# Moving the fp32 copy of a recurrent state from a PSUM bank to SBUF

## The chip, the cores and the metric

The kernel runs on one core of one Trainium2 chip. The metric is device time in microseconds (us), smaller is better. A time is that of one whole execution; the profiled execution has a span (first to last instruction of the program) and its own time around it.

## What is computed

A small network over 4 sequences of 1024 tokens with 128 features, in fp32:

```python
x = x + 0.5 * ffn(layernorm(x))            # ternary weights, gelu        ("pre")
x = x + rnn(layernorm(x))                  # h = tanh(Wi x_t + bi + Wh h + bh), 1024 steps
x = x + 0.5 * ffn(layernorm(x))            # the same weights again       ("post")
x = x + 0.5 * double_layernorm(layernorm(x))   # "N1", with gain and bias
x = x + trajectories(layernorm(x))         # differences of neighbours, 64 guides, window of 8
x = x + 0.5 * double_layernorm(layernorm(x))   # "N2"
```

The `rnn` line is a scan: step t needs the state of step t-1, and each step is a 128x128 matrix times four columns (one for each sequence), plus a precomputed input, through tanh. It is the only part that can't be run in parallel over time.

## The kernel before

**Tiles.** 4096 tokens are laid out time-major, so a tile of 128 tokens is 32 time steps of 4 sequences (`STEPS` = 32, `TILES` = 32). Iteration r runs the 32 recurrent steps of tile r, and between them, in slots k = 0 to 31 written out by hand, the work of other tiles: "pre" of tile r+1, "post" and N1 of tile r ("first"), the trajectory part of tile r-1 and N2 of tile r-2 ("traj", "last"). Every engine walks the same slots in the same order in its own in-order queue: on ScalarE and VectorE the recurrent `step` comes ahead of the `fill` of its slot; GpSimd has no recurrent work, only `fill`.

**A recurrent step.** The state is kept as a sum of two fp16 parts, `h_hi` and `h_lo`, so that TensorE can multiply it at 16 bits. PSUM tile `Z` holds the inputs of a tile's 32 steps, and the products are added to it.

1. ScalarE computes tanh of `Z` twice: into `h_hi` (fp16, SBUF, L377) and into `HF` (fp32, L378). The second one raises the semaphore `h`.
2. TensorE multiplies `h_hi` by three bf16 parts of Wh (`high_step`, three matmuls). At the same time VectorE subtracts `h_hi` from `HF` and rounds to fp16: `h_lo` (`step`, L466).
3. TensorE multiplies `h_lo` (`low_step`, one matmul), which raises `z`, for which ScalarE's next step waits.

**HF.** It is a whole PSUM bank, of which 128 columns are used, one set of four per step. The other seven banks are `Z0`, `Z1`, `U0`, `U1`, `T`, `DN` and `A`. At the start of the kernel, ahead of any recurrent step, `HF` also takes one column of sums for the threshold of the second ternary weight (L1013, read at L729).

**GpSimd's work.** All of it reads SBUF and writes SBUF. Wide operations: `g_low` (L302), the fp16 remainder of gelu, 128x256 elements, twice in a row for "pre" (slots 9 and 10) and twice for "post" (18 and 19); `n_xb` and `n_ug` of N2 (L327, L335) and of N1 (L352, L354), and `vn` (L332), each 128x128. Narrow ones: nine powers with one or two columns per tile (`root`, L308). VectorE's operations beside the recurrence include `mwg` (L636), a product of two SBUF columns, and `X` (L625), a sum of two SBUF tiles.

Of the kernel before, what the change touches and what calls it, by code (L numbers as in the profile page):

```python
# [22 lines left out]
P = 128  # L23
# [21 lines left out]
def build(nc, x, wup_t, wdown_t, wi_t, wh_t, b_i, b_h, guides, ln_g, ln_b, ident32, ident16, diag_mask,  # L45
          window_mats, window_eps, out):
    ctx = ExitStack()
    with ctx:  # L48
        def sb(name, shape, dt=fp32):
            return ctx.enter_context(nc.sbuf_tensor(name, shape, dt))  # L50

        def bank(name, dt=fp32):
            return ctx.enter_context(nc.psum_tensor(name, [P, 512], dt))
# [13 lines left out]
        ones32 = sb("ones32", [P, P])  # L67
# [17 lines left out]
        absum = sb("absum", [P, 2])  # L85
        warm = sb("warm", [P, 1])
        thr = sb("thr", [P, 4])
# [11 lines left out]


        h_hi = [sb(f"h_hi{i}", [P, P], fp16) for i in range(2)]
        h_lo = [sb(f"h_lo{i}", [P, P], fp16) for i in range(2)]


# [37 lines left out]


        Z = [bank("Z0"), bank("Z1")]
        HF = bank("HF")
        U = [bank("U0"), bank("U1")]
        T = bank("T")
        DN = bank("DN")
        A = bank("A")


        S = {}
# [219 lines left out]
        def _(act):  # L372
            def step(r, par, k):
# [3 lines left out]
                nc.scalar.activation(h_hi[par][:, cols], Z[par][:, cols], ACT.Tanh)  # L377
                nc.scalar.activation(HF[:, cols], Z[par][:, cols], ACT.Tanh).then_inc(h_ready, 1)  # L378

# [81 lines left out]
        def _(dve):  # L461
            def step(r, par, k):

                cols = slice(BATCH * k, BATCH * k + BATCH)
                dve.wait_ge(h_ready, r * STEPS + (k + 1))
                nc.vector.tensor_tensor(h_lo[par][:, cols], HF[:, cols], h_hi[par][:, cols],  # L466
                                        ALU.subtract).then_inc(hlo_ready, 1)
# [257 lines left out]
            def ternary_weights(w, i):  # L725

                dve.wait_ge(S["thr_sum"], i + 1)
                for sign in (0, 1):
                    nc.vector.tensor_scalar(thr[:, 2 * sign + i:2 * sign + i + 1], (A, HF)[i][:, 0:1],  # L729
                                            (0.5 - sign) / (FF * D), None, ALU.mult).then_inc(S["thr"], 1)  # L730
                dve.wait_ge(S["thr"], 2 * i + 2)
                nc.vector.tensor_scalar(wtmp[:, i, :], w32[:, i, :], thr[:, 2 + i:3 + i], None,
                                        ALU.is_lt).then_inc(S["below"], 1)
                dve.wait_ge(S["below"], i + 1)
                nc.vector.scalar_tensor_tensor(w[:], w32[:, i, :], thr[:, i:i + 1], wtmp[:, i, :], ALU.is_gt,  # L735
                                               ALU.subtract).then_inc(S["tern"], 1)
# [19 lines left out]
            def first_tile(k):  # L756

                if k == 0:
                    dve.wait_ge(S["in_x0"], 16)
                if k == 3:  # L760
                    sum_weights("in_up", 0)
                if k == 5:
                    sum_weights("in_down", 1)
                if k == 7:
                    ternary_weights(up_w, 0)
                if k == 8:
                    ternary_weights(down_w, 1)
                if k == 9:
                    recurrent_weights()
                if k == 16:  # L770
                    dve.wait_ge(S["in_mask"], 16)
# [68 lines left out]
        def _(pe):  # L840
            def mm(dst, stationary, moving, start, stop):
                return nc.tensor.matmul(dst, stationary, moving, start=start, stop=stop, skip_group_check=True)  # L842
# [89 lines left out]
            def fill(r, par, k, only=None):  # L932
# [76 lines left out]
                if isinstance(r, int) and r == -1 and k in (4, 5):  # L1009
                    i = k - 4  # L1010
                    pe.wait_ge(S["ones"], 1)
                    pe.wait_ge(S["abs"], i + 1)
                    mm((A, HF)[i][:, 0:1], ones32[:], absum[:, i:i + 1], True, True).then_inc(S["thr_sum"], 1)  # L1013
                if isinstance(r, int) and r == -1 and k == 5:
                    pe.wait_ge(S["tern"], 1)
                if isinstance(r, int) and r == -1 and k == 9:
# [11 lines left out]
            def iteration(r, par, rnn=True):  # L1028
                for k in range(STEPS):
                    step_needs_h = rnn and not (isinstance(r, int) and r == 0 and k == 0)  # L1030
                    if step_needs_h:
                        high_step(r, par, k)
                    if k:
                        middle(r, par, k - 1)
                    if step_needs_h:
                        low_step(r, par, k)
                    if k:
                        fill(r, par, k - 1)
# [12 lines left out]
            for r, stage, k in after_recurrence():  # L1051
                middle(r, r % 2, k, stage)
                fill(r, r % 2, k, stage)
# [64 lines left out]
```

## Time and profile before

| | |
|---|---|
| median of 3 runs | 793.02 us (792.55 to 793.47) |
| profiled execution, own time | 793.24 us |
| profiled execution, span | 791.4 us |
| TensorE busy | 625.4 us (79% of the span) |
| VectorE busy | 569.7 us (72%) |
| ScalarE busy | 385.4 us (49%) |
| GpSimd busy | 326.3 us (41%) |
| TensorE clock granted | 1.00 throughout |

The busy shares say how much work an engine had, not which of them sets the time. In the rows below a tile's name comes before `<-` and what it is made from after it; `128x4 f16<-128x4 f32` is its shape and type out and in.

### The profile page before, as it was taken

What the parts mean: (1) busy time and instruction counts of PE and PEld (TensorE: products, weight loads), DVE (VectorE), ACT (ScalarE), POOL (GpSimd) and SP (SyncE); (2) the same over time, 40 slices, a digit from 0 to 9 for tenths busy, and PEclk for the clock granted to TensorE, in tenths of its full rate; (3) what the DMA queues carried; (4) which work ended last, traced back from release to release, by engine and by line L of the source; (5) the groups of instructions that cost most, each with busy time, mean ns of one, the idle gap of its engine ahead of it and who ended that gap; (6) DMA issues with size and microseconds to landing.
All of it is one profiled execution on the core that took longest, in us unless ns stands there. A gap on an engine that the chain in (4) does not pass through costs nothing. (4 is left out here: it accounts for less than half of the span.)

```text
span 791.4 us, 22576 instructions
## 1 busy us (share of the span) xinstructions
PE 625.4 (79%) x6082; PEld 389.8 (49%) x6082; DVE 569.7 (72%) x3175; ACT 385.4 (49%) x2626; POOL 326.3 (41%) x595
## 2 busy tenths in 40 slices
PE   2677888888888888888888888888888888888731
PEld 1444555555555555555555555555555555555420
DVE  4445777777777777777777777777777777777665
ACT  1345455555454555545455555454555545455421
POOL 3214344444434444444444444434444444444342
DMA  7000000000000000000000000000000000000000
GB/s 176 2 1 5 4 6 8 9 7 3 7 7 3 7 7 7 7 3 7 4 6 7 7 7 3 7 7 3 7 7 7 7 3 7 3 6 9 8 7 10
DMA packets 15499, 7.99 MB, mean 10 GB/s; under 512 B 1328, under 2 KB 15344, under 8 KB 15472
## 3 DMA queue, kind: packets, MB, share of 16 engines
q1 hardware_dynamic: 15472, 7.67, 3.6%
q8 instruction: 12, 0.20, 0.1%
q14 instruction: 15, 0.12, 0.1%
HBM read 3.47 MB, written 2.10 MB: 7 GB/s over the span
## 5 line engine op out<-in xcount | busy, mean ns | idle before, releaser
L842 PE MATMUL Z<-h_hi,wh_parts 128*128 128x4 f16 x3069 | 248.0, 174 | 117.9 <-ACT HF L378 105.7
L377 ACT ACTIVATE h_hi<-Z 128x4 f16<-128x4 f32 x1024 | 178.3, 174 | 327.2 <-PE Z L842 320.0
L842 PEld LDWEIGHTS Z<-h_hi,wh_parts 128*128 128x128 bf16 x3069 | 163.6, 109 | 316.2 <-ACT HF L378 304.9
L466 DVE TENSOR_TENSOR h_lo<-HF,h_hi 128x4 f16<-128x4 f32 x1024 | 166.3, 162 | 165.7 <-ACT HF L378 143.3
L842 PE MATMUL Z<-h_lo,wh_low 128*128 128x4 f16 x1023 | 190.6, 186 | 0.0
L378 ACT ACTIVATE HF<-Z 128x4 f32<-128x4 f32 x1024 | 172.2, 168 | 0.0
L842 PEld LDWEIGHTS Z<-h_lo,wh_low 128*128 128x128 f16 x1023 | 106.0, 104 | 27.1
L302 POOL TENSOR_TENSOR pre_g_parts<-pre_g,pre_g_parts 128x256 f16<-128x256 f32 x64 | 42.9, 671 | 97.1 <-ACT pre_g L394 95.8
L308 POOL TENSOR_TENSOR n_r<-n_mv,p_mhalf 128x1 f32<-128x1 f32 x64 | 34.6, 541 | 82.7 <-DVE n_mv L486 82.7
L308 POOL TENSOR_TENSOR post_rms<-post_ss,p_half 128x1 f32<-128x1 f32 x32 | 17.5, 546 | 98.1 <-DVE post_junk L513 98.1
L302 POOL TENSOR_TENSOR post_g_parts<-post_g,post_g_parts 128x256 f16<-128x256 f32 x64 | 42.9, 671 | 22.6 <-ACT post_g L394 21.4
L842 PE MATMUL DN<-down_w,pre_g_parts 128*128 128x128 f16 x256 | 43.9, 294 | 7.8 <-POOL pre_g_parts L302 6.6
L308 POOL TENSOR_TENSOR pre_sd<-pre_mv,p_half 128x2 f32<-128x2 f32 x32 | 22.7, 710 | 49.3 <-DVE pre_mv L480 49.3
L842 PE MATMUL DN<-pre_g_parts 128*128 128x256 f16 x128 | 42.5, 387 | 0.0
L842 PE MATMUL DN<-down_w,post_g_parts 128*128 128x128 f16 x256 | 39.6, 291 | 2.3 <-POOL post_g_parts L302 2.3
L842 PE MATMUL DN<-post_g_parts 128*128 128x256 f16 x128 | 37.5, 398 | 0.0
L842 PE MATMUL U<-pre_a_hi,up_w 128*128 128x128 f16 x128 | 33.1, 292 | 1.7 <-DVE up_w L735 1.7
L666 DVE RECIPROCAL rec<-omt 64x64 f32<-64x64 f32 x64 | 34.1, 534 | 0.0
L308 POOL TENSOR_TENSOR pre_rms<-pre_ss,p_half 128x1 f32<-128x1 f32 x32 | 17.5, 546 | 38.4 <-DVE pre_junk L513 38.4
L842 PE MATMUL U<-post_a_hi,up_w 128*128 128x128 f16 x128 | 32.7, 291 | 0.7 <-DVE post_a_lo L495 0.7
L842 PE MATMUL U<-pre_a_lo,up_w 128*128 128x128 f16 x128 | 30.8, 292 | 0.0
L842 PE MATMUL U<-post_a_lo,up_w 128*128 128x128 f16 x128 | 30.8, 291 | 0.0
(185 smaller groups left out, 1260.6 us busy)
## 6 DMA issues: line engine op xcount, KB each, us to landing
result<-X SPq DMA_DIRECT2D x32, 64.0 KB, 1.5
emb_before<-emb SPq DMA_DIRECT2D x32, 62.0 KB
X<-x SPq DMA_DIRECT2D x3, 512.0 KB, 7.0
emb_before<-emb SPq DMA_DIRECT2D x32, 2.0 KB
X<-x SPq DMA_DIRECT2D x1, 448.0 KB, 7.4
w<-w_up_t SPq DMA_DIRECT2D x1, 256.0 KB, 2.8
w<-w_down_t SPq DMA_DIRECT2D x1, 256.0 KB, 3.4
wmats<-window_mats SPq DMA_DIRECT2D x1, 192.0 KB, 4.0
```

The source lines that it names most:

```text
L302: nc.gpsimd.tensor_tensor(f["g_parts"][:, b, 1, :], f["g"][:, half * 256:half * 256 + 256].rearrange("p (b c) -> p b c", b=2), f["g_parts" ...
L308: nc.gpsimd.tensor_tensor(dst, src, exponent, ALU.pow).then_inc(S[made], 1)
L377: nc.scalar.activation(h_hi[par][:, cols], Z[par][:, cols], ACT.Tanh)
L378: nc.scalar.activation(HF[:, cols], Z[par][:, cols], ACT.Tanh).then_inc(h_ready, 1)
L466: nc.vector.tensor_tensor(h_lo[par][:, cols], HF[:, cols], h_hi[par][:, cols], ALU.subtract).then_inc(hlo_ready, 1)
L666: nc.vector.reciprocal(rec[:, c], omt[:, c]).then_inc(S[f"rec{half}"], 1)
L842: return nc.tensor.matmul(dst, stationary, moving, start=start, stop=stop, skip_group_check=True)
```

## The change

`HF` becomes an SBUF tile of 128x128 fp32 in place of a PSUM bank. ScalarE's second tanh writes it there, and VectorE's subtraction reads both of its inputs from SBUF. The column of threshold sums moves to `DN`, a bank that is unused until the first down projection. Seven banks are in use in place of eight; one bank stays free. Nothing else changes: the order of work, the semaphores and the arithmetic are the same.

```diff
         h_hi = [sb(f"h_hi{i}", [P, P], fp16) for i in range(2)]
+        HF = sb("HF", [P, P])
         h_lo = [sb(f"h_lo{i}", [P, P], fp16) for i in range(2)]
...
         Z = [bank("Z0"), bank("Z1")]
-        HF = bank("HF")
         U = [bank("U0"), bank("U1")]
...
-                    nc.vector.tensor_scalar(thr[:, 2 * sign + i:2 * sign + i + 1], (A, HF)[i][:, 0:1],
+                    nc.vector.tensor_scalar(thr[:, 2 * sign + i:2 * sign + i + 1], (A, DN)[i][:, 0:1],
...
-                    mm((A, HF)[i][:, 0:1], ones32[:], absum[:, i:i + 1], True, True).then_inc(S["thr_sum"], 1)
+                    mm((A, DN)[i][:, 0:1], ones32[:], absum[:, i:i + 1], True, True).then_inc(S["thr_sum"], 1)
```

## Rows read from the trace of the kernel before

**Rows 1.** Source view, L378 and L466: durations min/median/max in ns, first and last start.

```profile
L378 ACT ACTIVATE HF<-Z x1024: 168/168/169, 23.9 to 754.6; 128x4 f32<-128x4 f32 x171
...
L466 DVE TENSOR_TENSOR h_lo<-HF,h_hi x1024: 155/163/165, 24.1 to 754.8; 128x4 f16<-128x4 f32 x171
```

**Rows 2.** Timeline of one recurrent step: start us, duration us, instruction.

```profile
400.39 0.17 ACT L378 ACTIVATE HF<-Z 128x4 f32<-128x4 f32 x1
400.60 0.16 DVE L466 TENSOR_TENSOR h_lo<-HF,h_hi 128x4 f16<-128x4 f32 x1 [0.22 <-ACT HF L378]
400.61 0.16 PEld L842 LDWEIGHTS Z<-h_hi,wh_parts 128*128 128x128 bf16 x3 [0.26 <-ACT HF L378]
...
400.81 0.10 PEld L842 LDWEIGHTS Z<-h_lo,wh_low 128*128 128x128 f16 x1
...
401.04 0.17 ACT L377 ACTIVATE h_hi<-Z 128x4 f16<-128x4 f32 x1
```

**Rows 3.** Groups of VectorE by shape: count, then busy us, mean ns.

```profile
L495 DVE TENSOR_TENSOR u_lo<-T,u_hi 128x128 f16<-128x128 f32 x32 | 9.3, 292 | 9.1 <-ACT u_hi L382 9.1
...
L495 DVE TENSOR_TENSOR ex_lo<-ex,ex_hi 64x128 f16<-64x128 f32 x32 | 8.8, 274 | 0.4 <-ACT ex_hi L382 0.4
...
L625 DVE TENSOR_TENSOR X<-n_ug,n_xb 128x128 f32 x26 | 7.6, 292 | 0.9
```

**Rows 4.** The page's costliest groups, with the same columns.

```profile
L377 ACT ACTIVATE h_hi<-Z 128x4 f16<-128x4 f32 x1024 | 178.3, 174 | 327.2 <-PE Z L842 320.0
...
L302 POOL TENSOR_TENSOR post_g_parts<-post_g,post_g_parts 128x256 f16<-128x256 f32 x64 | 42.9, 671 | 22.6 <-ACT post_g L394 21.4
```

**Rows 5.** Source view of L636 (from 100 to 760 us).

```profile
L636 DVE TENSOR_TENSOR mwg<-mw,igscale x29: 305/312/323, 102.2 to 742.0; 128x1 f32<-128x1 f32 x29
```

**Rows 6.** Timelines around two single instances of L636, in two stretches.

```profile
79.27 0.15 DVE L636 TENSOR_TENSOR mwg<-mw,igscale 128x1 f32<-128x1 f32 x1
...
777.65 0.45 POOL L327 TENSOR_TENSOR n_xb<-x,half_b 128x128 f32<-128x128 f32 x1
777.66 0.45 DVE L636 TENSOR_TENSOR mwg<-mw,igscale 128x1 f32<-128x1 f32 x1
```

**Rows 7.** Timeline: a power on GpSimd and VectorE's sum beside it.

```profile
401.89 0.54 POOL L308 TENSOR_TENSOR pre_rms<-pre_ss,p_half 128x1 f32<-128x1 f32 x1 [0.98 <-DVE pre_junk L513]
...
402.23 0.29 DVE L625 TENSOR_TENSOR X<-n_ug,n_xb 128x128 f32 x1
```

**Rows 8.** Timeline: a pair of `g_low` and the two subtractions inside it.

```profile
403.08 1.38 POOL L302 TENSOR_TENSOR post_g_parts<-post_g,post_g_parts 128x256 f16<-128x256 f32 x2 [0.65 <-ACT post_g L394]
...
403.45 0.16 DVE L466 TENSOR_TENSOR h_lo<-HF,h_hi 128x4 f16<-128x4 f32 x1 [0.29 <-ACT HF L378]
...
404.16 0.16 DVE L466 TENSOR_TENSOR h_lo<-HF,h_hi 128x4 f16<-128x4 f32 x1
```

**Rows 9.** Timeline, slots 13 to 15: GpSimd's N2 work and `vn`.

```profile
399.09 0.45 POOL L327 TENSOR_TENSOR n_xb<-x,half_b 128x128 f32<-128x128 f32 x1
399.17 0.16 DVE L466 TENSOR_TENSOR h_lo<-HF,h_hi 128x4 f16<-128x4 f32 x1
...
399.88 0.16 DVE L466 TENSOR_TENSOR h_lo<-HF,h_hi 128x4 f16<-128x4 f32 x1
399.90 0.40 POOL L332 TENSOR_TENSOR vn<-unit,c 128x128 f32<-128x128 f32 x1 [0.35 <-DVE c L641]
...
400.46 0.45 POOL L335 TENSOR_TENSOR n_ug<-n_u,half_g 128x128 f32<-128x128 f32 x1 [0.16 <-DVE n_u L491]
```

**Rows 10.** Timeline, slots 31 and 0: GpSimd's N1 work.

```profile
388.89 0.45 POOL L352 TENSOR_TENSOR n_xb<-x,half_b 128x128 f32<-128x128 f32 x1
...
389.17 0.16 DVE L466 TENSOR_TENSOR h_lo<-HF,h_hi 128x4 f16<-128x4 f32 x1 [0.20 <-ACT HF L378]
...
389.67 0.46 POOL L354 TENSOR_TENSOR n_ug<-n_u,half_g 128x128 f32<-128x128 f32 x1 [0.33 <-DVE n_u L491]
...
389.88 0.16 DVE L466 TENSOR_TENSOR h_lo<-HF,h_hi 128x4 f16<-128x4 f32 x1 [0.29 <-ACT HF L378]
```

## The prediction, made before the changed kernel was run

> **What bounds the kernel now.** I read the page first, for the busy shares: no engine is full, so something serial sets the time. Then I asked for the source view of the two recurrent lines. The 1024 steps start at 23.9 us and the last at 754.6 us [rows 1]: 730.7 us over 1023 steps, 0.714 us each, out of a span of 791.4 us. The recurrence is 92% of the time, so one nanosecond on its loop is worth 1.02 us, and work beside the loop costs nothing until it holds up one of its members.
>
> Next the timeline of one step [rows 2]. HF starts at 400.39 and takes 168 ns [rows 1], to 400.56. h_lo starts 0.04 later, at 400.60, and ends at 400.76. The weight load of the low product starts at 400.81, and the next h_hi at 401.04. TensorE's three loads of the high part ran from 400.61 to 400.77, so they were out of the way 0.04 us ahead of the low load. The loop is thus h_hi, HF, h_lo, low product; h_lo is on it with its whole 163 ns, and TensorE has about 0.04 us in hand. VectorE's other work fits around h_lo. Both instructions that the change touches lie on the loop.
>
> **The change, part by part.**
>
> *The write of HF.* The trace of before has no fp32 write of four columns to SBUF. The two bounds are HF itself into PSUM, 168 ns [rows 1], and h_hi, the same tanh of the same four columns into SBUF as fp16, 174 ns [rows 4]. The destination is what changes, so I take the second: +6 ns, +6 us in all; the range keeps 0.
>
> *The read of HF.* With inputs from PSUM and SBUF, u_lo takes 292 ns for 128 columns; with both from SBUF, X takes 292 and ex_lo, on 64 partitions, 274 [rows 3]. So h_lo keeps its 163 ns or loses 18. X has the full 128 partitions and, like h_lo, starts from a wait: I take no change, 0 us, and keep -18 us for the range.
> VectorE: DVE Perf Modes in the Trainium skill (section on the TRN2 errata) gives 58 cycles of fixed cost from SBUF and 120 from PSUM at 0.96 GHz, an estimate by that page of 65 ns less for each read; the equal 292 ns of [rows 3] do not agree. By the page's figure h_lo would cease to set the loop and TensorE's loads would, so the gain would end at the 0.04 us in hand, 41 us.
>
> *A second input from SBUF, beside GpSimd.* This is the term that decides. mwg is a product of two SBUF columns. With no GpSimd operation beside it, it takes 0.15 us, the first of [rows 6]. When n_xb started 10 ns ahead of it, it took 0.45 us and ended at 778.11, where n_xb ended at 778.10 [rows 6]. In the 29 instances of the steady stretch it took 305 to 323 ns [rows 5], there with n_xb (399.09 to 399.54 in the tile shown, [rows 9]) having begun ahead of it. So a VectorE operation with two SBUF inputs gives its result only when the wide GpSimd operation that it falls into is done, about 0.02 us after it. h_lo today has one input in PSUM and is not held: 163 ns in the midst of the same n_xb [rows 9], and never over 165 [rows 1]. After the change it has two in SBUF.
>
> A held h_lo then ends 0.02 us after the GpSimd operation in place of 0.163 after its own start, so it loses what is left of that operation minus 0.143 us. In each tile:
> - The post g_low pair [rows 8], 671 ns each [rows 4]: the first ends at 403.75, 0.30 after the h_lo of 403.45: 0.155 lost. The second h_lo has 0.30 left of the second g_low too, but comes 0.155 later now while GpSimd, which is behind with the pair, does not: 0.145 left, nothing lost. Were the second operation to shift as well, it would lose 0.155 again. The pre pair has the same pattern: 0.31 for both.
> - n_xb of slot 13 [rows 9]: ends 399.54, h_lo 399.17, 0.37 left: 0.23.
> - n_ug of slot 15: ends 400.91 [rows 9], h_lo 400.60 [rows 2], 0.31 left: 0.17.
> - n_xb of slot 31 [rows 10]: 0.17 left: 0.03. n_ug of slot 0: 0.25 left: 0.10.
> - vn starts 0.02 after the h_lo of 399.88 [rows 9] and is not in its way. After the change the h_lo of slot 13 loses 0.23, while mwg, which vn waits for, is no longer held in its turn; vn could then run first and hold the h_lo of slot 14. It lasts 0.40, so at most 0.26; I take nothing and put 0.14 into the upper bound.
>
> Sum: 0.31 + 0.23 + 0.17 + 0.03 + 0.10 = 0.84 us a tile. GpSimd's operations are started by steps of the loop, so they keep their phase from tile to tile, and this repeats about 31 times: +26 us. Upper bound: both second halves and vn, (0.84 + 0.31 + 0.14) x 31 = 40 us. Lower bound of this term where it acts: two of the losses escape by a shift of phase, 0.5 x 31 = 15 us.
>
> *Powers.* Nine operations of one or two columns a tile also run on GpSimd, for 0.54 us or so. X, with two SBUF inputs, starts at 402.23 in the middle of a power that runs to 402.43 and takes the same 0.29 us as on average [rows 3, 7]. I count nothing for them.
> SBUF — State Buffer in the Trainium skill (section Who interferes with whom) says that the pair of ports is taken for the whole instruction and that the loser fully blocks; [rows 6] agree for n_xb, [rows 7] do not for the power.
>
> *The rest.* The threshold sums move from one bank to another ahead of the loop, once, same instructions: 0. The freed bank is used by nobody: 0. ScalarE's work behind HF might start a little later if the SBUF write holds the engine longer, by no more than the 6 ns on the loop in its fullest slots: counted. GpSimd in turn may wait for an h_lo, under 0.1 us each; its results have that time, as the loop is the later one in the same slots.
>
> **Sum.** +6 + 0 + 26 = +32 us. On the profiled execution's span, 791.4 + 32 = 823.4, and on its own time, 793.24 + 32 = 825.2; the median of the runs is 0.2 below that time, so 825 us, 4.0% slower. A time within 0.2% (1.6 us) of before is what a measurement of this kernel can't tell from no change.
>
> **Rivals.**
> - *Reads get shorter and nothing is held.* That ends faster. If mwg's 0.45 us had another cause than its second input, h_lo would keep 163 ns or less; with ex_lo's 18 ns less [rows 3] and HF unchanged, 793 - 18 = 775 us. For it: the trace has no four-column subtraction with two SBUF inputs. Against: mwg's end follows n_xb's end from two different starts [rows 5, 6]. It decides as soon as the holds sum to under 18 us. Chance 0.06.
> - *Nothing is held, and the write's 6 ns is met by a shorter read:* 793 us, within 0.2%. Chance 0.03.
> - *Nothing is held, the write costs 6 ns:* 799 us. Chance 0.04. So far these three share the one doubt.
> - *Powers hold too.* By the page named above this would be so. Each holds for 0.54 - 0.14 = 0.40 us; a step is 0.714, so 56% of nine meet an h_lo, for 0.2 us on average: 1.0 us a tile, 31 us more, 856 us. Against it stand [rows 7]. Chance 0.04.
> - *The holds act as I say:* 825 us, chance 0.83, with its own range of 806 (15 for the holds, HF +6, h_lo -8) to 839 (40 and 6).
>
> **How the numbers follow.** The forecast is the likeliest case. Its own range, cut at the upper end by what needs all bounds at once, leaves less than 2 in 10 outside: 806 to 836. Slower by over 0.2%: 0.83 + 0.04 + 0.04 = 0.91. Same: 0.03. Faster: 0.06.
>
> **What the changed profile would show.** HF at 174 ns. h_lo with a minimum near 163, most of them there, and a second group of about seven in 32 between 190 and 400 ns, each ending just behind a g_low, n_xb or n_ug; its mean is then 163 + 26000/1024 = 188 ns. ScalarE's idle time before h_hi grows by about the same 26 us. mwg falls from 312 ns towards 150, as h_lo waits in its stead. The steps outside those slots last 0.72 us. It is wrong if h_lo has one duration throughout, if h_lo's minimum falls by 10 ns or more, if the powers have held subtractions beside them, or if HF takes over 180 ns.

## The result, and the profile after

| | before | after |
|---|---|---|
| median of 4 runs (before: one more run than above) | 793.16 us | 818.67 us (818.54 to 818.75) |
| span of the profiled execution | 791.4 us | 816.6 us |

The ratio is 1.0322, with a 95% interval from 1.0304 to 1.034: 25.5 us, or 3.2%, slower. The prediction was 825 us, with a range from 806 to 836.

The page of the kernel after, the groups of the recurrent step:

```profile
L377 ACT ACTIVATE h_hi<-Z 128x4 f16<-128x4 f32 x1024 | 177.3, 173 | 353.6 <-PE Z L842 344.4
...
L466 DVE TENSOR_TENSOR h_lo<-HF,h_hi 128x4 f16<-128x4 f32 x1024 | 191.9, 187 | 179.1 <-ACT HF L378 154.0
...
L842 PEld LDWEIGHTS Z<-h_lo,wh_low 128*128 128x128 f16 x1023 | 106.0, 104 | 52.1 <-DVE h_lo L466 12.7
...
L378 ACT ACTIVATE HF<-Z 128x4 f32<-128x4 f32 x1024 | 172.2, 168 | 0.0
```

HF, now in SBUF, takes the 168 ns that it took into PSUM [rows 1]. h_lo is the one member of the loop that grew: its mean went from 162 to 187 ns, 1024 times 25 ns, which is the whole loss of 25.5 us. ScalarE's wait for `Z` in front of h_hi grew with it, from 320.0 [rows 4] to 344.4 us.

The source views of h_lo and mwg after, with durations min/median/max:

```profile
L466 DVE TENSOR_TENSOR h_lo<-HF,h_hi x1024: 152/164/385, 24.0 to 779.9; 128x4 f16<-128x4 f32 x171
```

```profile
L636 DVE TENSOR_TENSOR mwg<-mw,igscale x29: 145/146/147, 103.5 to 766.7; 128x1 f32<-128x1 f32 x29
```

The median of h_lo has hardly moved (163 before, [rows 1]), but the maximum has, from 165 to 385: most of them are as before and a few per tile are long. mwg takes 146 ns in place of 305 to 323 [rows 5], as in [rows 6] with no GpSimd operation beside it: h_lo now waits ahead of it in VectorE's queue, for the same n_xb.

The timeline after, slots 10 to 15 of one tile, to be laid beside [rows 9]:

```profile
408.64 1.42 POOL L302 TENSOR_TENSOR pre_g_parts<-pre_g,pre_g_parts 128x256 f16<-128x256 f32 x2 [2.98 <-ACT pre_g L394]
...
409.03 0.29 DVE L466 TENSOR_TENSOR h_lo<-HF,h_hi 128x4 f16<-128x4 f32 x1 [0.55 <-ACT HF L378]
...
411.23 0.46 POOL L327 TENSOR_TENSOR n_xb<-x,half_b 128x128 f32<-128x128 f32 x1
411.34 0.37 DVE L466 TENSOR_TENSOR h_lo<-HF,h_hi 128x4 f16<-128x4 f32 x1
...
412.12 0.40 POOL L332 TENSOR_TENSOR vn<-unit,c 128x128 f32<-128x128 f32 x1 [0.42 <-DVE c L641]
412.26 0.28 DVE L466 TENSOR_TENSOR h_lo<-HF,h_hi 128x4 f16<-128x4 f32 x1 [0.22 <-ACT HF L378]
...
412.87 0.45 POOL L335 TENSOR_TENSOR n_ug<-n_u,half_g 128x128 f32<-128x128 f32 x1 [0.35 <-DVE n_u L491]
...
413.08 0.26 DVE L466 TENSOR_TENSOR h_lo<-HF,h_hi 128x4 f16<-128x4 f32 x1 [0.29 <-ACT HF L378]
```

Each long h_lo ends 0.02 us behind a wide GpSimd operation: n_xb ends at 411.69 and h_lo at 411.71, vn at 412.52 and h_lo at 412.54, n_ug at 413.32 and h_lo at 413.34.

The loss by slot, from the same trace: the median duration of h_lo in that slot over the tiles, less 163 ns, against what the prediction had.

| slot | GpSimd operation | foreseen, ns | measured, ns |
|---|---|---|---|
| 10, 19 | first g_low, pre and post | 155, 155 | 131, 129 |
| 11, 20 | second g_low | 0, 0 | 34, 0 |
| 13 | n_xb of N2 | 230 | 199 |
| 14 | vn | 0 (bound 140) | 111 |
| 15 | n_ug of N2 | 170 | 93 |
| 26 | a power, post_rms | 0 | 14 |
| 31, 0 | n_xb and n_ug of N1 | 30, 100 | 31, 93 |
| sum | | 840 | 835 |

835 ns times 31 tiles is 25.9 us. In all other slots the median is between 161 and 165 ns.

### The profile page after: what moved, and what is told of

The parts are those of the page before. It is cut to its first block and busy times, and to the rows that moved or that the text cites. A ratio compares the mean times of both kernels' runs of the same rounds, so it can differ in the third digit from the quotient of the medians.

```text
span 816.6 us, 22576 instructions
## 1 busy us (share of the span) xinstructions
PE 638.7 (78%) x6082; PEld 386.6 (47%) x6082; DVE 585.5 (72%) x3175; ACT 385.1 (47%) x2626; POOL 328.8 (40%) x595
## 5 line engine op out<-in xcount | busy, mean ns | idle before, releaser
L377 ACT ACTIVATE h_hi<-Z 128x4 f16<-128x4 f32 x1024 | 177.3, 173 | 353.6 <-PE Z L842 344.4
L466 DVE TENSOR_TENSOR h_lo<-HF,h_hi 128x4 f16<-128x4 f32 x1024 | 191.9, 187 | 179.1 <-ACT HF L378 154.0
L378 ACT ACTIVATE HF<-Z 128x4 f32<-128x4 f32 x1024 | 172.2, 168 | 0.0
```

## The experiments

All are compared with runs of the kernel before on the same chip, whose median was there between 792.8 and 793.4 us. The slots are those of h_lo, and the losses are medians as above.

**One part alone: the threshold sums in DN, HF left in PSUM.**

```diff
-... thr ..., (A, HF)[i][:, 0:1], ...
+... thr ..., (A, DN)[i][:, 0:1], ...
-mm((A, HF)[i][:, 0:1], ones32[:], absum[:, i:i + 1], True, True)
+mm((A, DN)[i][:, 0:1], ones32[:], absum[:, i:i + 1], True, True)
```

> The kernel before, with only the two threshold sums moved from the bank of HF to DN; HF stays in PSUM. Every theory that puts the loss in the place of HF expects 793 us, as before (within 0.2%). The rival that the loss came from the other part of the change expects 818 us.

Measured: 793.46 us against 793.43, ratio 1.0001 (0.9991 to 1.001). The place of HF is the whole effect.

**GpSimd's wide work taken away, with HF in SBUF and with HF in PSUM.** The five 128x128 operations and g_low are cut down in the same way in both:

```diff
-nc.gpsimd.tensor_tensor(N2["xb"][:], x5[:], half_b[:], ALU.add)
+nc.gpsimd.tensor_tensor(N2["xb"][:, 0:4], x5[:, 0:4], half_b[:, 0:4], ALU.add)
...
```

> The kernel after, in which GpSimd's six kinds of wide operations (g_low, n_xb and n_ug of N1 and N2, vn) take only 4 columns (g_low two in each of two blocks); the rest of those results is left out and stays zero. Theory of the held second input: the h_lo that were held run free, all but the one beside the power of slot 26 (14 ns a tile), so the time falls by 25 us to 793 to 794 us, and h_lo is 163 ns in all other slots. Rival, that an h_lo with both inputs in SBUF costs something by itself or that the longer loop has another cause: 805 to 818 us, the h_lo mean stays above 170 ns.

> The control: the same narrowing on the kernel before, with HF in PSUM (the same parts of the results are left out). If the wide operations of GpSimd cost the loop nothing while HF is in PSUM, the time stays at 791 to 793.5 us. If GpSimd's work is a brake of its own, whatever h_lo reads, this falls by as much as the other one, to some 768 us.

Measured: 793.38 us with HF in SBUF (ratio 1.0000, 0.9990 to 1.0009) and 792.01 us with HF in PSUM (0.9981, 0.9971 to 0.999). The source view of h_lo with HF in SBUF and GpSimd's operations narrow:

```profile
L474 DVE TENSOR_TENSOR h_lo<-HF,h_hi x1024: 152/163/201, 22.8 to 754.3; 128x4 f16<-128x4 f32 x171
```

With HF in SBUF the narrowing gives back all of the loss, 25 us; with HF in PSUM it gives 1.4. So 24 of the 25.5 us need both: the second SBUF input and a wide GpSimd operation beside it. What is left between the two narrow kernels, 1.4 us, is all that HF's place costs without them, the power of slot 26 included (14 ns in 31 tiles, 0.4 us).

**A GpSimd operation that only writes.**

```diff
-nc.gpsimd.tensor_tensor(f["g_parts"][:, b, 1, :], f["g"]..., f["g_parts"][:, b, 0, :], ALU.subtract)
+nc.gpsimd.tensor_tensor(tiny[s, half][:], p_half[:, 0:1], p_half[:, 1:2], ALU.subtract)
+nc.gpsimd.memset(scratch[s, half][:], 0.0)    # 672 fp32 columns
```

> The kernel after, with each g_low replaced by a narrow difference of one column and a GpSimd memset of 672 fp32 columns, which writes SBUF and reads nothing; the low part of gelu is left out and stays zero. It should last about as long as g_low (0.1 us plus 0.83 ns a column, from the 206 ns of the memset of 128 columns at the start: 0.66 us). If only GpSimd's reads hold a VectorE operation with two SBUF inputs, the losses of slots 10, 11 and 19 (131 + 34 + 129 ns a tile, 31 times, 9 us) go: 809.5 us, with h_lo at 163 ns there. If any GpSimd operation on SBUF holds it, the time stays near 818 us, with h_lo near 290 ns in slots 10 and 19.

Measured: 812.81 us, ratio 1.0239 (1.0222 to 1.0256). The timeline of slots 10 and 11:

```profile
406.57 0.19 POOL L307 TENSOR_TENSOR tiny_pre<-p_half 128x1 f32<-128x1 f32 x1 [2.98 <-ACT pre_g L398]
...
406.70 0.66 POOL L308 MEMSET scratch_pre<- 128x672 f32 x1
...
406.97 0.16 DVE L470 TENSOR_TENSOR h_lo<-HF,h_hi 128x4 f16<-128x4 f32 x1 [0.55 <-ACT HF L382]
...
407.44 0.66 POOL L308 MEMSET scratch_pre<- 128x672 f32 x1
...
407.50 0.48 PE L846 MATMUL DN<-down_w,pre_g_parts 128*128 128x128 f16 x3
...
407.68 0.16 DVE L470 TENSOR_TENSOR h_lo<-HF,h_hi 128x4 f16<-128x4 f32 x1
...
407.96 0.21 PE L846 MATMUL Z<-h_lo,wh_low 128*128 128x4 f16 x1
```

h_lo starts 0.27 us into a memset that has 0.39 left and takes 0.16 us. This GpSimd operation, which writes as long as g_low lasts and reads nothing, holds no h_lo; what holds it is on the side of the reads. The time fell by 5.9 us where 9 were expected. Most of the rest is a new loss on TensorE: the narrow operation in front makes the pair later, TensorE's down products come at 407.50 to 407.98, and the low product starts 0.11 after h_lo is made, not 0.05. The step of slot 11 lasts 799 ns in place of 714. That this lateness is the cause was read from the trace, not tried by itself.

**vn alone.**

```diff
-nc.gpsimd.tensor_tensor(vn[:], unit[:], c1[:].to_broadcast([P, D]), ALU.mult)
+nc.gpsimd.tensor_tensor(vn[:, 0:4], unit[:, 0:4], c1[:].to_broadcast([P, 4]), ALU.mult)
```

> The kernel after, with vn made for 4 columns only (the rest of that result is left out and stays zero). If the 111 ns that h_lo loses in slot 14 are its wait for vn, they go, 3.4 us: 815.3 us, with h_lo at 163 ns in slot 14; the h_lo of slot 15 may lose up to what n_ug has left, if n_u no longer shares its time with vn. If slot 14 is late only because slot 13 is, nothing changes: 818.7.

Measured: 815.75 us, ratio 1.0285 (1.0268 to 1.0302), 2.9 us less. The loss of slot 14 is vn:

```profile
410.87 0.20 POOL L333 TENSOR_TENSOR vn<-unit,c 128x4 f32<-128x4 f32 x1 [0.43 <-DVE c L642]
411.01 0.16 DVE L467 TENSOR_TENSOR h_lo<-HF,h_hi 128x4 f16<-128x4 f32 x1 [0.22 <-ACT HF L379]
```

**The same work at another phase.** Nothing is left out; only waits are added to HF in SBUF:

```diff
+pool.wait_ge(S["hlo"], r * STEPS + 14)   # ahead of n_xb of N2; 15 ahead of vn, 16 ahead of n_ug,
+...                                      # 32 and 33 ahead of N1's n_xb and n_ug
```

> The kernel after, complete, with one more wait ahead of each of the five 128x128 operations of GpSimd (n_xb and n_ug of N1 and N2, vn): each starts only when an h_lo has just been made (slots 13, 14, 15, 31 and the next 0), so that it lies between two of them (0.45 us in a step of 0.71). Theory of the held second input: the losses of these slots (199 + 111 + 93 + 31 + 93 = 527 ns a tile) go, 16 us: 802.5 us, h_lo at 163 ns in those slots, and about 290 still in slots 10 and 19. Rival, that the amount of GpSimd work beside the loop decides and not which h_lo falls into it: 818 us, as nothing is removed. If the later results hold up VectorE or TensorE: over 803.

Measured: 804.13 us, ratio 1.0141 (1.0124 to 1.0158). Slots 13 to 15 and what GpSimd does between them:

```profile
404.82 0.16 DVE L476 TENSOR_TENSOR h_lo<-HF,h_hi 128x4 f16<-128x4 f32 x1
...
405.06 0.51 POOL L329 TENSOR_TENSOR n_xb<-x,half_b 128x128 f32<-128x128 f32 x1 [0.32 <-DVE h_lo L476]
...
405.53 0.16 DVE L476 TENSOR_TENSOR h_lo<-HF,h_hi 128x4 f16<-128x4 f32 x1 [0.22 <-ACT HF L388]
...
405.77 0.43 POOL L336 TENSOR_TENSOR vn<-unit,c 128x128 f32<-128x128 f32 x1 [0.21 <-DVE h_lo L476]
```

In these three slots the same operations, all done, cost the loop nothing when each begins behind an h_lo and is all but over at the next. That gives back 14.5 us of 25.5. The forecast was 802.5; most of the rest is in slot 1:

```profile
418.76 0.45 POOL L364 TENSOR_TENSOR n_ug<-n_u,half_g 128x128 f32<-128x128 f32 x1 [0.23 <-DVE h_lo L476]
418.86 0.52 DVE L554 SCALAR_TENSOR_TENSOR v_lo<-v_hi,v 128x129 f16<-128x129 f16 x1
419.29 0.15 DVE L476 TENSOR_TENSOR h_lo<-HF,h_hi 128x4 f16<-128x4 f32 x1
```

v_lo, ahead of h_lo in VectorE's queue and with two SBUF inputs as well, now falls into the moved n_ug: 0.52 us, with a median of 280 ns before. h_lo starts 87 ns behind HF there and not 33.

**g_low in two halves.**

```diff
-nc.gpsimd.tensor_tensor(f["g_parts"][:, b, 1, :], ...)             # 256 columns
+for j in (2 * half, 2 * half + 1):
+    done = nc.gpsimd.tensor_tensor(f["g_parts"][:, j, 1, :], ...)  # 128 columns
```

> As the aligned kernel, and each g_low is made in two operations of 128 columns in place of one of 256. The first of a slot then ends about when h_lo starts, and the second starts behind its read. Theory of the held second input: an h_lo can lose no more than what is left of a 0.43 us operation; by the phases of the profile after (g_low starts 0.40 us ahead of h_lo) slots 10 and 19 lose 0 to 30 ns and slots 11 and 20 up to 100: 794 to 799 us. Rival, amount of work: no faster than the aligned one, or slower, as GpSimd's work grows.

Measured: 819.6 us, ratio 1.0337 (1.0319 to 1.0354). This expectation fell, by 20 us. The timeline, with the four halves of a pair in one row:

```profile
409.46 1.70 POOL L303 TENSOR_TENSOR pre_g_parts<-pre_g,pre_g_parts 128x128 f16<-128x128 f32 x4 [2.98 <-ACT pre_g L405]
409.86 0.43 DVE L477 TENSOR_TENSOR h_lo<-HF,h_hi 128x4 f16<-128x4 f32 x1 [0.55 <-ACT HF L389]
```

The second half by itself, in the same tile, and the third beside `diff`, VectorE's difference of neighbouring tokens with two SBUF inputs:

```profile
409.85 0.43 POOL L303 TENSOR_TENSOR pre_g_parts<-pre_g,pre_g_parts 128x128 f16<-128x128 f32 x1
...
410.21 0.28 DVE L625 TENSOR_TENSOR diff<-emb,emb_before 128x128 f32<-128x128 f32 x1
...
410.23 0.55 POOL L303 TENSOR_TENSOR pre_g_parts<-pre_g,pre_g_parts 128x128 f16<-128x128 f32 x1
```

A half lasts 0.43 us, so the first is over at 409.89, just after h_lo has started. Yet h_lo takes 0.43 and ends at 410.29, just behind the second half. The expectation had the second half start behind h_lo's read. But two GpSimd operations that stand back to back overlap by 0.04 us in the trace, and the second half starts 6 to 13 ns ahead of the h_lo of slots 10 and 19, in 31 tiles each. It has 0.416 us left when h_lo starts, and by the prediction's own sum h_lo should lose that less 0.143, which is 0.27 us: its median over the tiles is 434 ns in slot 10 and 436 in slot 19.

Where VectorE is first, GpSimd is the one that waits. `diff` starts 0.02 us ahead of the third half and takes its usual 278 ns, and the third half has a median of 547 ns in place of 426.

**The same split, with a pause.** A wait on a semaphore of its own between the halves:

```diff
+if j == 2 * half:
+    done.then_inc(S[s + f"part{half}"], 1)
+    pool.wait_ge(S[s + f"part{half}"], n)
```

> The aligned and split kernel (819.6 us, h_lo 434 ns in slots 10 and 19, held through two GpSimd operations in a row), complete, with a wait on a semaphore between the two halves of a split g_low. Theory of the hand-over: a waiting VectorE operation gets in only where GpSimd pauses between two operations; back to back, GpSimd's next one goes first. Then h_lo falls to about 163 ns in slots 10 and 19, while slots 11 and 20 now meet a half in the middle and lose some 130 ns each: 803 to 806 us. Rival, that splitting costs by the greater amount of GpSimd work: 819 us or more, h_lo still over 400 ns in slots 10 and 19.

Measured: 811.83 us, ratio 1.0245 (1.0228 to 1.0262).

```profile
405.85 1.96 POOL L303 TENSOR_TENSOR pre_g_parts<-pre_g,pre_g_parts 128x128 f16<-128x128 f32 x4 [2.98 <-ACT pre_g L408]
406.24 0.16 DVE L480 TENSOR_TENSOR h_lo<-HF,h_hi 128x4 f16<-128x4 f32 x1 [0.55 <-ACT HF L392]
...
406.35 0.57 POOL L303 TENSOR_TENSOR pre_g_parts<-pre_g,pre_g_parts 128x128 f16<-128x128 f32 x1
...
406.95 0.37 DVE L480 TENSOR_TENSOR h_lo<-HF,h_hi 128x4 f16<-128x4 f32 x1
...
408.04 0.16 DVE L480 TENSOR_TENSOR h_lo<-HF,h_hi 128x4 f16<-128x4 f32 x1 [0.44 <-ACT HF L392]
```

With more GpSimd time and one more wait, h_lo of slot 10 is back at 0.16 us, so the amount of GpSimd work is not what held it. The theory that a waiting VectorE operation is let in only where GpSimd pauses is not shown by this: the pause also moves the second half (by itself in the row from 406.35) to 0.11 us behind the start of h_lo and no longer ahead of it. The next kernel tells the two apart. The time did not reach 803 to 806. h_lo of slot 11 (406.95) loses 178 ns, and the step after it lasts 1.06 us: the pair now ends 0.26 us later than in one with no pause (1.96 against 1.70), and TensorE's matmuls waited for the halves 37 times, 21.7 us in all, against 2 times and 8.6 us, on the queue that also holds the recurrent products.

**The post pair behind an h_lo.** The aligned kernel with one wait more:

```diff
+if only is None and k == 18:
+    pool.wait_ge(S["hlo"], r * STEPS + 20)
 g_low("post", n_a, k - 18)
```

> The aligned kernel (804.1 us), complete, with the first post g_low also waiting until the h_lo of slot 19 is made. The pair then runs from 0.20 to 0.87 and 0.92 to 1.59 us after the start of that h_lo; the next ones start at 0.71 and 1.44 and lose some 15 and 0 ns in place of 129. Held-input theory: 3.5 us less, 800.6 us, h_lo at 163 ns in slot 19 and under 190 in slot 20. Rival, that TensorE, which waits for the pair's results, or the power of slot 21 behind it is now late for the loop: 804 us or more.

Measured: 806.7 us, ratio 1.018 (1.0163 to 1.0197). The rival was right here:

```profile
410.19 1.29 POOL L302 TENSOR_TENSOR post_g_parts<-post_g,post_g_parts 128x256 f16<-128x256 f32 x2 [1.25 <-DVE h_lo L478]
...
410.66 0.22 DVE L478 TENSOR_TENSOR h_lo<-HF,h_hi 128x4 f16<-128x4 f32 x1
...
410.82 0.67 POOL L302 TENSOR_TENSOR post_g_parts<-post_g,post_g_parts 128x256 f16<-128x256 f32 x1
...
411.01 0.27 PE L854 MATMUL DN<-down_w,post_g_parts 128*128 128x128 f16 x1
...
411.07 0.21 PE L854 MATMUL Z<-h_lo,wh_low 128*128 128x4 f16 x1
```

(The row from 410.82 is the second operation of the pair by itself.) h_lo of slot 19 is free and that of slot 20 loses 53 ns in place of 129 in slot 19. But h_lo is made at 410.88, and its product starts at 411.07 and not 0.05 later: the first down product of the pair stands ahead of it in TensorE's queue and waited for the half that ended at about 410.86. The step lasts 924 ns. By the trace, what the phase saves at VectorE it loses at TensorE, and more; the wait of TensorE was not tried by itself.

This pair also decides on the pause. It has none: the second operation starts at 410.82, 0.04 us before the first ends. h_lo had started 0.16 us earlier, inside the first, and ends at 410.88, 0.02 behind the first and 0.61 ahead of the end of the second. So it is in all 31 tiles. A held h_lo is thus served between two operations that stand back to back. Every h_lo that a wide operation held in these kernels ended 14 to 25 ns behind the one that had started before it; one that started behind h_lo, back to back or not, held none.

No complete version with HF in SBUF came down to the kernel before, and none of the readings pointed to one that would beat it.

## Why the prediction was right

**The loop.** That h_lo is on it with its whole duration held: 25 ns more in each of 1024 steps are the 25.5 us. The step outside the held slots still lasts 713 to 716 ns; the forecast of 720 carried the term that follows.

**The write of HF.** This term missed. It was sized at +6 ns from h_hi and measured 0: 168 ns in SBUF as in PSUM, 0 us in place of 6. h_hi's 6 ns more are not the price of the destination alone. These 6 us make up nearly the whole distance from 825 to 818.7.

**The read of HF.** Taken as 0, and it is 0: a median of 163 before and 164 after. The 65 ns less that VectorE: DVE Perf Modes in the Trainium skill (section on the TRN2 errata) would give by the estimate above did not appear.

**The second SBUF input.** Shown by the runs: it needs the wide GpSimd work, it does not bother h_lo with one input in PSUM, it comes from GpSimd's reads, and it goes when the same work is moved between two h_lo. SBUF — State Buffer in the Trainium skill (section Who interferes with whom) says the same of reads against writes: two SBUF inputs contend with a GpSimd instruction that reads SBUF, "not with one that only writes it"; by that rule the write-only kernel frees h_lo, and the trace agrees, with 0.16 us inside a memset of 0.66.

**Its size.** 26 us foreseen, 25.6 measured, but by errors that cancel, as the table shows: that this term came out so close is luck. Five of its parts were off. What failed in most of them is the phase: the sum took the distances between GpSimd's starts and h_lo from the rows of before, and in the kernel after they differ by 0.02 to 0.16 us.
- Slots 10 and 19 lost 131 and 129, not 155. The g_low that they meet starts 0.39 to 0.40 us before h_lo and not 0.37 [rows 8], because the gelu ahead of it now takes 392 ns and not 414 (below).
- Slot 13 lost 199 and not 230. n_xb starts 0.11 us ahead of h_lo, where it had been 0.08 [rows 9].
- vn, put at nothing with a bound of 0.14, took 111. The reason was the one named: c1 no longer waits behind a held mwg, and vn runs ahead of the h_lo of slot 14.
- Slot 15 lost 93 and not 170. n_ug starts 0.21 us ahead of h_lo, where it had been 0.14 [rows 2, 9], as n_u behind the delayed h_lo no longer shares its time with vn; in the steady tiles n_u went from a median of 377 to 334 ns over both uses.
- Slot 11 lost 34. diff starts 0.11 us ahead of the second pre g_low, which lasts 703 ns in place of 672; the post pair, with no such operation, lost nothing, as foreseen.

**The powers.** "I count nothing" was nearly right, though one of the named signs of being wrong, a subtraction held beside a power, did show, with 14 ns. The h_lo of slot 26 starts 0.03 us after a power starts and loses 14 ns; the ones of slots 21 and 30 start 0.07 after and that of slot 17 starts 0.13 after, and they lose none. In slot 2 a power of two columns starts together with h_lo; in the four tiles where it is first by 5 to 10 ns, h_lo takes 197 to 201 ns. So only the first moments of a power hold here, which would fit its reading one column. The rival at 856 us is out.

**The rivals on the other side.** 775, 793 and 799 us each needed h_lo not to be held; it is.

## What to carry to other kernels

Before moving an operand of a VectorE operation from PSUM to SBUF, count how many of its inputs are in SBUF afterwards. With two, it can be held by a wide GpSimd operation that reads SBUF and started first, as by all six kinds here, and a short operation on a serial loop then pays for the whole of the long one's remainder. An idle-looking GpSimd at 41% busy cost 3.2% here, and the trace of before already held the price, in a bystander (mwg, 148 to 454 ns for one column). Where the move is needed, look at which of the two starts first: the same work placed between two steps gave back over half, as long as nothing on TensorE waits for its results.

## What the runs showed of the hardware

- What holds a VectorE operation with two SBUF inputs is a wide GpSimd operation that started first, if only by 6 to 13 ns: 434 ns, to the end of one of 426. One that starts after it does not, back to back or not: 216 ns, with a second operation that started 0.16 us behind it.
- GpSimd waits too. An operation that started behind diff lost 121 ns with 261 ns of diff left (547 in place of 426), and 31 with 174 left (703 in place of 672): what is left, less some 0.14 us, as for h_lo.
- A long VectorE operation of one input is not safe either when it goes from SBUF to SBUF: in the last kernel `omt` (64x128, L671) starts inside the second post g_low and has a median of 608 ns, where its median before was 185. It was not tried by itself.
- ScalarE's destinations are not independent. With HF in PSUM, the gelu into SBUF behind it had a mean of 414 ns, with HF in SBUF 392; the fp16 gelu directly behind that one went from a median of 381 to 405. HF itself keeps its 168 ns. The narrow kernels show the same, 415 with HF in PSUM and 392 with HF in SBUF. The reason stays open.
